# Reordering the first image's pairs in a fused attention kernel: sums, weight splits and image maxima in other places

## The edit

- VectorE, first image: the join "22" is put ahead of `q_part` (the loops keep the order before).
- VectorE: `image_max`, the maxima of image 1, and the scale factors from maxima go between the low parts of the two rows of probabilities (`between_rows`), some in other units than before; `a_part(2)` goes from unit (1, 0, 1) to (0, 1, 1), `a_part(3)` from (1, 1, 0) to (2, 0, 0), and `m_part(0)` to the end of unit (1, 0, 0). A unit is (k, half, u).
- ScalarE: `m_part`, `a_part` of the first image go ahead of the exponentials of row 0, and in unit (0, 0, 1) `q_copy` goes ahead of those of row 1.
- TensorE, unit (0, 0, 1): the turn of the maxima's column goes to bank D and to an earlier place, and `m_product(6, 0)` to a later one.
- The queue's engine: the loads of images 6 and 7 for the maxima are issued one turn earlier.

```diff
@@ -163,7 +163,7 @@
         a_scale_ready, m_scale_ready = sem("a_scale_ready"), sem("m_scale_ready")
         res_ready = sem("res_ready")
         x_scale_ready = sem("x_scale_ready")
-        maxima_taken = sem("maxima_taken")
+        first_maxima, maxima_taken = sem("first_maxima"), sem("maxima_taken")
         x0_in = [sem(f"x0_in{n}") for n in range(2)]
         x0_scale_ready, ao_scale_ready = sem("x0_scale_ready"), sem("ao_scale_ready")
         a_kept = sem("a_kept")
@@ -295,9 +295,9 @@
                 if early:
 
                     sp.wait_ge(a_made, HEADS)
-                turn_unit(2 * k, 0, 0, early)
                 if first and k == 3:
                     see_next(7, 8)
+                turn_unit(2 * k, 0, 0, early)
                 turn_unit(2 * k, 0, 1, early)
                 if prep and not early:
                     if first and k == 1:
@@ -307,9 +307,9 @@
                 if early:
 
                     sp.wait_ge(m_made, HEADS)
-                turn_unit(2 * k + 1, 1, 0, early)
                 if first and k == 2:
                     see_next(6, 6)
+                turn_unit(2 * k + 1, 1, 0, early)
                 turn_unit(2 * k + 1, 1, 1, early)
                 if first and k == 1:
                     turn_quarter(k, i, par)
@@ -529,6 +529,9 @@
                     turn_v(6, 0)
                     turn_v(7, 1)
                 if not later and not half and u == 1:
+
+                    pe.wait_ge(summed, SUM["21"])
+                    turn_column(2, D_BANK)
                     pe.wait_ge(a_kept, 3)
                     turn_v(4, 2)
                     turn_v(5, 3)
@@ -573,12 +576,6 @@
                 if first:
                     pe.wait_ge(w_kept_act, 7)
                     a_product(4, 3)
-                if not later and not half and u == 1:
-                    pe.wait_ge(wo_in, 16)
-                    pe.wait_ge(wv_kept, HEADS)
-                    pe.wait_ge(q_copied, 4)
-                    turn_column(2, Q_BANK + 1)
-                    m_product(6, 0)
                 if not later and half and u == 0:
                     m_product(4, 2)
 
@@ -586,6 +583,9 @@
                 score_product(k, half, u, "7", U_BANK, S3, (1, 1, 0), False)
                 if not first:
                     pe.wait_ge(summed, 4 * (n - 1) + SUM["21"])
+                if not later and not half and u == 1:
+
+                    pe.wait_ge(column_read, 3)
                 score_product(k, half, u, "4", D_BANK, A22, (1, 1, 1), True)
 
                 if not later and half and u == 0:
@@ -614,6 +614,10 @@
                         pe.wait_ge(column_read, 6)
                     out_bank(k - 1, 1)
                 if not later and not half and u == 1:
+                    pe.wait_ge(wo_in, 16)
+                    pe.wait_ge(wv_kept, HEADS)
+                    pe.wait_ge(q_copied, 4)
+                    m_product(6, 0)
                     m_product(5, 1)
 
                 pe.wait_ge(summed, 4 * n + SUM["22"])
@@ -764,14 +768,14 @@
                 first = not later and not half and not u
                 m = None if first else n
                 copy(m, "u1", "1", 0, "11")
+                if not later and not half and u == 1:
+                    q_copy(f + 1, 0, Q_BANK)
+                    q_copy(f + 1, 1, Q_BANK + 1)
                 if first:
                     keep(6, 4, 3, 0)
                     keep(7, 5, 3, 1)
                     keep_v(0, 6)
                     keep_v(1, 7)
-                if not later and not half and u == 1:
-                    keep_v(2, 4)
-                    keep_v(3, 5)
                 if not later and half and u == 0:
                     keep_m(1, 5)
                 if not first:
@@ -780,7 +784,9 @@
                 if first:
                     keep_a(3, 4)
                 if not later and not half and u == 1:
-                    keep_m(0, 6)
+                    keep_v(2, 4)
+                    keep_v(3, 5)
+                    a_part(1)
                 if not later and half and u == 0:
                     q_copy(f + 1, 0, Q_BANK)
                     q_copy(f + 1, 1, Q_BANK + 1)
@@ -791,21 +797,21 @@
                 if u == 0 and later:
                     y_part(f - 2, 1)
                 if not later and not half and u == 1:
-                    a_part(1)
+                    keep_m(0, 6)
                 if not later and half and u == 0:
                     keep_m(3, 5)
-                exps(n, half, u, 0)
-                if u == 0 and not (last and half) and (later or not half):
-                    q_copy(f + 1, 0, Q_BANK)
-                    q_copy(f + 1, 1, Q_BANK + 1)
                 if not later and half and u == 1:
                     a_part(2)
                 if first_image and k == 1:
                     if not half and u == 0:
                         act.wait_ge(m_scale_ready, 1)
                     m_part(2 * half + u)
-                    if not half and u == 1:
-                        a_part(3)
+                if first_image and k == 2 and not half and u == 0:
+                    a_part(3)
+                exps(n, half, u, 0)
+                if u == 0 and not (last and half) and later:
+                    q_copy(f + 1, 0, Q_BANK)
+                    q_copy(f + 1, 1, Q_BANK + 1)
 
             def pair(k, first_image, last):
                 for half in range(2):
@@ -1047,8 +1053,27 @@
                 bias_of(n, half, 1, "12")
 
 
-            seen_in = {(1, 1, 0): (0, 1), (1, 1, 1): (2,), (2, 0, 0): (3, 4), (2, 0, 1): (5,), (2, 1, 0): (6, 7),
-                       (3, 0, 0): (8, 9), (3, 1, 0): (10, 11)}
+            seen_in = {(1, 0, 1): (0,), (1, 1, 0): (1,), (1, 1, 1): (2, 3), (2, 0, 0): (4,), (2, 0, 1): (5, 6),
+                       (2, 1, 0): (7,), (2, 1, 1): (8, 9), (3, 0, 1): (10, 11)}
+
+            def between_rows(at):
+
+                if at == (0, 0, 1):
+                    scale(2, AO0, D_BANK, TOP).then_inc(ao_scale_ready, 1)
+                    dve.tensor_copy(a_power[:, 1:HEADS], col(AO0 + 1).to_broadcast([P, HEADS - 1]))
+                if at in ((0, 1, 0), (0, 1, 1)):
+                    i = at[2]
+                    dve.wait_ge(x_in[1], 16)
+                    largest(part_max(i), image(1)[:, i * (IMAGE // 2):(i + 1) * (IMAGE // 2)]).then_inc(
+                        first_maxima, 1)
+                if at == (1, 0, 0):
+                    scale(3, M0, Q_BANK, TOP).then_inc(m_scale_ready, 1)
+                    link(scale(4, XS0, Q_BANK + 1, X_TOP))
+                for i in seen_in.get(at, ()):
+                    if i == 0:
+
+                        dve.wait_ge(first_maxima, 3)
+                    image_max(FIRST + i // 2, i % 2).then_inc(maxima_taken, 1)
 
             def unit(k, half, u, first_image, last):
                 f = 2 * k + half
@@ -1057,10 +1082,8 @@
                 at = (k, half, u) if first_image else None
                 if at != (0, 0, 0):
                     finish_unit(n - 1, 1 - half if u == 0 else half)
-                    if at == (1, 0, 1):
-                        m_part(0)
-                        a_part(2)
                     probs_part(n - 1, 0)
+                    between_rows(at)
                     probs_part(n - 1, 1)
                 if at == (0, 1, 0) or u == 0 and later:
                     row_inverses(f - 1, 1 - half)
@@ -1070,19 +1093,16 @@
                 if at == (0, 0, 0):
                     a_max(1)
                     a_max(2)
-                if at == (0, 0, 1):
-                    scale(2, AO0, Q_BANK + 1, TOP).then_inc(ao_scale_ready, 1)
-                    dve.tensor_copy(a_power[:, 1:HEADS], col(AO0 + 1).to_broadcast([P, HEADS - 1]))
-                if at == (1, 0, 0):
-                    scale(3, M0, Q_BANK, TOP).then_inc(m_scale_ready, 1)
-                    link(scale(4, XS0, Q_BANK + 1, X_TOP))
                 if u == 0 and later:
                     y_part(f - 2, 0)
                 if at == (3, 1, 1):
                     link(scale(5, XO0, Q_BANK + 1, X_TOP))
+                if first_image:
+                    join_22(n)
                 if u == 1 and not (last and half):
                     q_part(f + 1, 1 - half)
-                join_22(n)
+                if not first_image:
+                    join_22(n)
                 join_21(n)
                 if u == 0:
                     dve.tensor_scalar(exp_scale[:, half:half + 1], score_scale[:, bass.ds(k // HEADS, 1)],
@@ -1115,23 +1135,20 @@
                 if at == (0, 1, 0):
                     m_max(0)
                     m_max(1)
-                    dve.wait_ge(x_in[1], 16)
-                    for i in range(2):
-                        ins = largest(part_max(i), image(1)[:, i * (IMAGE // 2):(i + 1) * (IMAGE // 2)])
-                    link(ins)
-                    link(dve.tensor_reduce(col(XS0), half_max[:, 0:2], AX.X, ALU.max))
                 if at == (0, 1, 1):
+                    a_part(2)
                     m_max(2)
```

(9 more changed lines are left out.)

## The program it belongs to

```python
xf = x.reshape(8, 1024, 256)
qkv = einsum('bnc,cd->bnd', xf, W_qkv).reshape(8, 1024, 4, 768)
q, k, v = split(qkv, 3, axis=-1)
atten = einsum('bihd,bjhd->bijh', q, k) * 256 ** -0.5
atten = softmax(atten, axis=2)
res = einsum('bijh,bjhd->bihd', atten, v).reshape(8, 1024, 1024)
out = einsum('bnd,dc->bnc', res, W_out) + b_out + xf
```

## Baseline

| | before |
|---|---|
| median of 3 runs | 1642.98 us (1642.7 to 1643.32) |
| the profiled execution | 1643.65 us |
| its span in the profile | 1641.8 us |
| TensorE (PE) busy | 1612.1 us, 98% |
| VectorE (DVE) busy | 1137.2 us, 69% |
| ScalarE (ACT) busy | 964.3 us, 59% |
| GpSimd (POOL) busy | 646.6 us, 39% |
| PE busy, 400 to 500 us | 100.00 us, DVE 68.12 us |
| PE busy, 60 to 130 us | 8.49, 8.54, 9.58, 9.29, 8.11, 9.71, 6.42 of each 10 us |
| granted clock, 110 to 120, 120 to 130, 130 to 140 us | 1.00, 0.66, 1.00 |
| load of a whole image, 1024 KB, median from issue to landing | 5.6 to 6.7 us |

### Its profile

The page is one execution under the profiler, slowest core; times in us unless marked ns, Lnnn a source line. Parts: engine busy times, 40 slices in busy tenths (PEclk is TensorE's granted clock), DMA queues, the critical chain, the costliest instruction groups (busy, mean ns, idle before and its releaser), DMA issues. The chain is left out here.

```text
span 1641.8 us, 31055 instructions
## 1 busy us (share of the span) xinstructions
PE 1612.1 (98%) x8211; PEld 811.5 (49%) x8211; DVE 1137.2 (69%) x2343; ACT 964.3 (59%) x1445; POOL 646.6 (39%) x635
## 2 busy tenths in 40 slices
PE   8889999999999999999999999999999999999998
PEld 5434445455455455455455455455455455455454
DVE  5777876676676676676676676676676676676674
ACT  5655655655655655655655655655655655655653
POOL 2156345443345443345443345443345443322120
PEclk9999999999999999999999999999999999999999
DMA  8456666555554554555544555545554554554543
GB/s 240 88 106 112 123 125 98 99 118 116 98 105 91 124 118 91 98 105 117 123 92 91 123 105 117 97 92 117 97 105 92 97 118 92 97 93 80 110 94 79
DMA packets 628258, 175.73 MB, mean 107 GB/s; under 512 B 604544, under 2 KB 627200, under 8 KB 628224
## 3 DMA queue, kind: packets, MB, share of 16 engines
q1 hardware_dynamic: 628224, 175.32, 54.0%
HBM read 16.91 MB, written 8.39 MB: 15 GB/s over the span
## 5 line engine op out<-in xcount | busy, mean ns | idle before, releaser
L442 PE MATMUL ps<-probs_t,x_nat 128*128 128x512 f16 x3072 | 715.4, 379 | 0.3 <-issue 0.2
L392 PE MATMUL ps<-x_turn,q_t 128*128 (+1 forms) x2688 | 644.5, 379 | 18.0 <-DVE row_max L985 13.1
L729 ACT ACTIVATE wqk<-score,exp_bias,exp_scale 128x1024 f16<-128x1024 f32 x256 | 316.8, 1238 | 359.6 <-DVE exp_bias L1013 359.6
L951 DVE TENSOR_TENSOR wqk<-score,wqk 128x1024 f16<-128x1024 f32 x256 | 322.6, 1260 | 288.7 <-ACT score L731 288.5
L442 PEld LDWEIGHTS ps<-probs_t,x_nat 128*128 (+1 forms) x3072 | 300.8, 98 | 350.5 <-issue 2.3
L392 PEld LDWEIGHTS ps<-x_turn,q_t 128*128 128x128 f16 x2688 | 260.7, 98 | 326.8 <-DVE row_max L985 18.0
L723 ACT ACTIVATE wqk<-ps 128x512 f32<-128x512 f32 x384 | 225.7, 588 | 278.2 <-PE ps L392 278.2
L1199 POOL TENSOR_TENSOR q_s<-q_s 128x256 f32<-128x256 f32 x63 | 49.9, 791 | 860.8 <-ACT q_s L710 860.8
L731 ACT ACTIVATE score<-score,exp_bias,exp_scale 128x1024 f32<-128x1024 f32 x256 | 314.6, 1229 | 0.0
L985 DVE CUSTOM_DVE_ANT_0 score<-wqk,ps,row_max 128x512 f32<-128x512 f32 x256 | 190.5, 744 | 48.0 <-PE ps L392 23.6
L985 DVE CUSTOM_DVE_ANT_0 score<-wqk,ps 128x512 f32<-128x512 f32 x256 | 175.3, 685 | 67.4 <-ACT wqk L723 28.1
(11 more groups left out here) (101 smaller groups left out, 746.3 us busy)
## 6 DMA issues: line engine op xcount, KB each, us to landing
probs_t<-wqk SPq DMA_TRANSPOSE x512, 3.2
x_res<-in_x_dram SPq DMA_DIRECT2D x7, 1024.0 KB, 5.6
out_dram<-x_res SPq DMA_DIRECT2D x7, 1024.0 KB, 4.6
wqk<-in_L_conv_W_qkv_dram SPq DMA_DIRECT2D x4, 512.0 KB, 7.6
wo<-in_x_dram SPq DMA_DIRECT2D x2, 1024.0 KB, 6.7
wv<-in_x_dram SPq DMA_DIRECT2D x2, 1024.0 KB, 6.6
x_res<-in_x_dram SPq DMA_DIRECT2D x2, 512.0 KB, 5.9
wv<-in_L_conv_W_qkv_dram SPq DMA_DIRECT2D x2, 512.0 KB, 5.0
```

The source lines that it names most:

```text
L392: mm = pe.matmul(ps[:, bank, :], q_t[:, half, l, left, u * P:(u + 1) * P], x_blocks(k, g, r, n, c), start=(begin and (l, r) == (0, 0)), st ...
L442: mm = pe.matmul(ps[:, Y_BANK + c, :], lhs, probs_t[:, half_of, r, j, :], start=(j == 0 and (l, r) == (0, 0)), stop=(j == JT - 1 and (l, r ...
L729: act.activation(probs_n[:, row, 0, :], score[:, row, :], ACT.Exp, bias=exp_bias[:, row:row + 1], scale=exp_scale[:, half:half + 1]).then_ ...
L951: dve.tensor_tensor(probs_n[:, row, 1, :], score[:, row, :], probs_n[:, row, 0, :], ALU.subtract).then_inc(probs_split, 1)
```

## On the chip

New time over old: 0.9912, so faster.

| | before | after |
|---|---|---|
| median of 4 runs | 1643.15 us (1642.7 to 1645.38) | 1628.84 us (1627.54 to 1631.41) |
| ratio after to before | | 0.9912, 95% interval 0.9895 to 0.9929 |
| the profiled execution | 1643.65 us | 1628.51 us |
| its span | 1641.8 us | 1626.7 us |
| TensorE busy | 1612.1 us | 1607.6 us |

What follows compares the result with a forecast made beforehand. TensorE, busy 100.00 of 100 us from the second image on, bounds the kernel, so only first-image pauses pay. 6.3 + 3.5 + 1.5 + 1.5 - 1.5 = 11.3 us gives 1631.7 us, range 1627.5 to 1637.5.

Steps and rivals of the forecast that it cites:

- Pause and slow clock should go: Second pair, join behind VectorE's 3.51 us wait for M's high part: 3.58 us pause and slow clock vanish, 6.3 us.
- the slow stretch at its full length: After the 3.58 us pause, the product with M and two groups beside it: slow stretch estimated at 2.9 us.
- The join put ahead of the queries' low part: First image: product 3 runs beside the low part; 0.2 to 1.0 us per place, five give about 3.5 us.
- The bound: Limit on the join's gain: product 1 still needs the queries' low part, so each place gives 0.2 to 1.0 us.
- the join fits into the low part's wait for GpSimd: VectorE: the 0.68 us join, put ahead, fits into the low part's 0.66 us wait for GpSimd.
- The small waits of the first two pairs: TensorE's small waits there, 3 us together, should fall by about half, 1.5 us.
- unit (0, 0, 1) gives 1.5 us: Unit (0, 0, 1) of the first pair: another 1.5 us, beside the five join places.
- 1.5 us taken off for the images that may not have landed: Maxima between rows in units where images 5 and 6 may not have landed: 1.5 us subtracted from the gain.

Runs made afterwards that it cites:

- moves of the first pair: Kernel before with only the k = 0 parts: query copies, column turn, product M, image 1 maxima, scales and low part of A 2 moved; 1638.96 us, ratio 0.9969.

## Looking back

### Why the prediction was right

**The main cause.** The change takes pauses of TensorE out of the first image; behind it TensorE does not pause (500.00 us busy of the 500 from 245 us on), so what the first image saves comes off the end. The largest piece, 7.3 of the 16.1 us that the first image got shorter, is the stretch around unit (1, 1, 0), 31.96 us before and 24.64 after. There TensorE waited 3.58 us for a join, and its next three groups then took 2.9 us more at half clock (granted clock 0.50 from 124 to 128 us). The join was late because VectorE first waited 3.51 us for ScalarE to make the high part of M behind its exponentials, and then did 4.1 us of other work. Put back into the changed kernel alone, wait and work lengthened that stretch by 6.49 us and brought the 3.58 us pause back. With the high parts ahead of the exponentials as the only change the kernel before went from 1645.11 to 1638.81 us. The Trainium skill ("TensorE: Matmul & The Clock Gate", "Architectural detail: the array is 16× 32×32, not 1× 128×128") says that ScalarE and VectorE take instructions strictly first in, first out; by that rule the join can't pass the low part that waits, and the trace agrees: the join starts right behind it and the work that follows it, at 123.33 us before and at 108.35 us after.

**Pause and slow clock should go, 6.3 us.** They went, and the stretch was 7.3 us shorter. (3.58 and 2.9 us are 6.5, not 6.3.) What this step left open is that VectorE's wait and its work were needed together: with the wait kept and only the two maxima and the low part of A moved, the pause was 0.19 us and the clock stayed full. Removing the wait gave 4.99 us in this stretch, removing the work 2.37 us, as later joins then stood in the way. It also took the slow stretch at its full length. With the moves of the first pair as the only change the same 3.58 us pause was followed by the full clock, and the stretch was only 0.52 us shorter than before, because TensorE then waited 0.59 and 1.28 us for later joins. In full the 2.9 us came only together with the rest of the change, with which no join is waited for in this stretch.

**The join put ahead of the queries' low part, 0.2 to 1.0 us at each of five places, about 3.5 us.** This was near in sum: moved alone it gave 2.8 us over the first image, and taken out of the changed kernel it cost 5.0 us there, 1.7 of them by a slow stretch of the clock. The bound was named rightly: product 1 then waits for the low part (2.6 us in all after). That the join fits into the low part's wait for GpSimd held in part: in unit (1, 0, 1) VectorE in the changed kernel stands still for 0.83 us ahead of the join, and the low part follows with no wait. Place by place it came out otherwise. With the join as the only change, the stretch before unit (1, 1, 0) won 1.23 us and the next one lost 0.83, where TensorE waited 0.72 us for a copy and 1.27 us for a join that had not held it up before.

**The small waits of the first two pairs fall by half, 1.5 of 3 us, and unit (0, 0, 1) gives 1.5 us.** This is the mis-sized term. With the joins of these pairs (two of the five places, about 1.4 us) the forecast gave 4.4 us to the first three stretches; they got 8.7 us shorter. The waits that the trace names there were 10.4 us before and 3.2 after. Three of them, 5.45 us, were for joins at the ends of units, and 0.9 us is left in their place, where 2.9 us of gain was forecast; the others were 4.9 us and not 3, and 2.3 are left. The moves of the first pair alone did 3.84 us of it in the first two stretches, and I estimate 5.4 with the clock full. The forecast gave those moves only 1.5 us and a share of the small waits. They put query copies, maxima and scale factors where ScalarE and VectorE stood waiting; which of them did how much was not run. The join alone gave 0.23 us in the first stretch. The rest of the 8.7 us, 1.5, comes with the number of pauses, eleven before and two after: groups that follow at once overlap by 0.16 us in the timeline (one starts at 96.57, takes 2.75 and so ends at 99.32, the next starts at 99.16), and each pause loses that too.

**1.5 us taken off for the images that may not have landed.** This was right in kind and too small. VectorE waited 2.30 and 3.46 us for images 5 and 6. The two stretches of the third pair got 0.6 us longer in the changed kernel, while the join ahead alone had made them 2.0 us shorter; the difference, 2.6 us, I put down to these waits, which is worked out across kernels; neither the place of these maxima nor the earlier loads were run by themselves.

**The sum.** Forecast 1631.7 us, measured 1628.84 us, inside the range of 1627.5 to 1637.5. The gain came 3 us larger than forecast: the mis-sized term alone was 4.3 us too small, and the images' waits took about 1 us of that back. By stretches 4.4 + 6.3 + 0.6 = 11.3 was forecast and 8.7 + 7.3 + 0.1 = 16.1 came, less 1.07 us by which the start happened to take longer in that profile; the medians say 14.3 us.

### What to carry to other kernels

Where one engine is busy all the time, read its few pauses in the written-out first pass, and for each ask what stood ahead of the late instruction on its own engine: a wait for work that a third engine could have done earlier is the first thing to move, into a wait that this third engine has anyway. Undo one part at a time in both directions: here either of two removals ended the pause, but they were worth 5.0 and 2.4 us. Work moved to an earlier unit has to be checked against the load that it reads. A pause or a slow stretch that is removed pays out only as far as the next late instruction lets it: here 2.9 us of slow clock less gave 0.5 us while VectorE's later joins stayed where they were.

### What the runs showed of the hardware

The slow clock does not follow a pause of a given length each time. After the same 3.58 us pause, ahead of the same products, TensorE's next groups took 2.9 us more in the kernel before, 1.8 us more with the join ahead alone, 1.7 us more with the pause put back into the changed kernel, and nothing more with the first pair's moves alone, where the product with M took 1.47 us at once and the granted clock was 1.00 from 120 to 130 us. Shorter pauses were followed by it too. After a 2.32 us pause in the first pair six products took 1.47 us in the changed kernel and 2.74 us with the first pair's moves alone and with the pause put back; after the 2.98 us pause of the kernel before nine took 2.12 us there and 3.56 us with the maxima moved; after a 2.24 us pause nine took 3.02 us with the join back behind the low part. So the 2.9 us in the sum of the forecast was what one profile had, not a price of the pause. The first stretch, with the same pause in both, differed by 1.60 us between the changed kernel and the one with the pause put back behind it, so a difference of that size between two profiles need not come from the change. The Trainium skill ("TensorE: Matmul & The Clock Gate", "What's actually happening") says that the chip's watch over TensorE's activity is free-running and doesn't start with the kernel; by that rule the same pause may or may not be followed by the half clock, and the traces agree. That this is the cause was not shown here.
